# Two-row pieces: two images share the partitions, half-height matmuls in the first stage, and no loops

### What is the reference?

```python
def dct_filter(n):
    v = jnp.arange(n, dtype=jnp.float32)[:, None]
    j = jnp.arange(n, dtype=jnp.float32)[None, :]
    f = jnp.cos(jnp.pi * (0.5 + j) * v / n) / jnp.sqrt(jnp.float32(n))
    return f * jnp.where(v != 0, jnp.sqrt(2.0), 1.0)

def reference(x):
    g = x.reshape(16, 32, 8, 128, 128)
    m = jnp.mean(g, axis=(2, 3, 4), keepdims=True)
    s = jnp.var(g, axis=(2, 3, 4), keepdims=True)
    n = ((g - m) / jnp.sqrt(s + 1e-5)).reshape(x.shape)
    y = jnp.einsum('bchw,vw->bchv', n, dct_filter(128))
    return x + jnp.einsum('bchv,kh->bckv', y, dct_filter(128))
```

### What was edited?

The loops of all engines become straight code for all 512 groups. A partition now holds two neighbouring rows of an image, so that an image fills 64 partitions and two images share the 128; a DMA piece is 1 KB. Stage 1 sums over 64 partitions: per pair of images, once for each of the two rows of a partition (`e`) and each image (`i`), with the DCT matrix split accordingly, and image 0 goes to one bank of `t_ps`, image 1 to the other. The columns of the result come out in an order (`f`, `i`, `k`) in which stage 2 gives two rows per partition again. ScalarE's copy interleaves the two images. The corner correction spans all partitions, with a factor of zero on all but two. The statistics keep their form. The core of the diff:

```diff
+ROWS = 2
+HALF = P // ROWS
+DUOS = IMAGES // ROWS
...
-    groups_in = x.rearrange("b (g c) h w -> (b g) h c w", c=IMAGES)
-    pairs_out = out.rearrange("b (q c) h w -> (b q) h c w", c=PAIR * IMAGES)
+    assert groups % RING == 0
+    groups_in = x.rearrange("b (g d i) (p e) w -> (b g) (i p) d (e w)", d=DUOS, i=ROWS, e=ROWS)
+    pairs_out = out.rearrange("b (q d i) (p e) w -> (b q) (i p) d (e w)", d=PAIR * DUOS, i=ROWS, e=ROWS)
+    dct_rows_in = dct_t.rearrange("(p e) k -> p (e k)", e=ROWS)
...
-        def over_steps(engine, step, first=-STATS_AHEAD):
-            for j in range(first, RING):
-                step(0, j)
-            if iterations > 2:
-                with engine.Fori(1, iterations - 1) as it:
-                    for j in range(RING):
-                        step(it, j)
-            for j in range(RING + RESIDUAL_LAG):
-                step(iterations - 1, j)
...
+            def load(g):
+                s = slot(g)
+                if s % PAIR == 0 and inside(g - RING):
+                    sp.wait_ge(stored[s // PAIR], turn(g) * 16)
+                sp.dma_start(x_ring[:, s, :].rearrange("p (d w) -> p d w", d=DUOS),
+                             groups_in[g]).then_inc(loaded[s], 16)
+
+            def store(g):
+                s = slot(g) // PAIR
+                sp.wait_ge(out_done, g // PAIR + 1)
                 sp.dma_start(
-                    pairs_out[it * (RING // PAIR) + j // PAIR],
-                    x_ring[:, s * PAIR:(s + 1) * PAIR, :].rearrange("p g (i w) -> p (g i) w", w=P),
+                    pairs_out[g // PAIR],
+                    x_ring[:, s * PAIR:(s + 1) * PAIR, :].rearrange("p g (d w) -> p (g d) w", d=DUOS),
                 ).then_inc(stored[s], 16)
...
+            def take_mean_off(g):
+                s, b = slot(g) - 1, g // BATCH % 2
+                corner = x_ring[:, s:s + PAIR, 0:COLS:ROWS * P]
+                shift = dc_shift[:, b, s % BATCH:s % BATCH + PAIR]
+                dve.wait_ge(added, g + 1)
+                nc.vector.tensor_tensor(corner, corner, shift.unsqueeze(2).broadcast_to([P, PAIR, DUOS]),
                                         ALU.add).then_inc(out_done, 1)
...
+            for e in range(ROWS):
+                nc.vector.tensor_copy(dct_split[:, e, :, :],
+                                      dct_by_rows[:, e, :].rearrange("p (k f) -> p f k", f=ROWS)).then_inc(
+                                          dct_split_done, 1)
...
+                    into = t_sb[:, g % T_RING, :].rearrange("p (n i k) -> p i n k", i=ROWS, k=HALF)[:, bank, :, :]
+                    nc.scalar.activation(into, t_ps[g % 2][:, cols].rearrange("p (n k) -> p n k", k=HALF),
                                          ACT.Identity).then_inc(t_copied, 1)
...
-            def stage1(it, j):
-                s = slot(j)
-                pe.wait_ge(loaded[s], (it + j // RING + 1) * 16)
-                for i in range(IMAGES):
-                    bank = i // (BANK // P)
-                    if i % (BANK // P) == 0 and inside(it, j - 2):
-                        pe.wait_ge(t_copied, 2 * (it * RING + j - 2) + bank + 1)
-                    cols = slice(i * P, (i + 1) * P)
-                    last = nc.tensor.matmul(t_ps[j % 2][:, cols], x_ring[:, s, cols], dct[:, :],
-                                            start=i % (BANK // P) == 0, stop=True, skip_group_check=True)
-                    if (i + 1) % (BANK // P) == 0:
-                        last.then_inc(t_done, 1)
-
-            def stage2(it, j):
-                if inside(it, j - 2):
-                    pe.wait_ge(added, it * RING + j - 1)
-                for i in range(IMAGES):
-                    bank = i // (BANK // P)
-                    if i % (BANK // P) == 0:
-                        pe.wait_ge(t_copied, 2 * (it * RING + j) + bank + 1)
-                    cols = slice(i * P, (i + 1) * P)
-                    last = nc.tensor.matmul(y_ps[j % 2][:, cols], t_sb[:, j % T_RING, cols], dct[:, :],
-                                            start=i % (BANK // P) == 0, stop=True, skip_group_check=True)
+            def stage1(g):
+                s = slot(g)
+                pe.wait_ge(loaded[s], (turn(g) + 1) * 16)
+                for d in range(DUOS):
+                    for e in range(ROWS):
+                        for i in range(ROWS):
+                            if d == 0 and e == 0 and inside(g - 2):
+                                pe.wait_ge(t_copied, 2 * (g - 2) + i + 1)
+                            rows = slice(i * HALF, (i + 1) * HALF)
+                            cols = slice((d * ROWS + e) * P, (d * ROWS + e + 1) * P)
+                            last = nc.tensor.matmul(
+                                t_ps[g % 2][:, i * BANK + d * P:i * BANK + (d + 1) * P], x_ring[rows, s, cols],
+                                dct_split[rows, e, :, :].rearrange("p f k -> p (f k)"),
+                                start=d == 0 and e == 0, stop=e == ROWS - 1, skip_group_check=True)
+                            if d == DUOS - 1 and e == ROWS - 1:
+                                last.then_inc(t_done, 1)
+
+            def stage2(g):
+                if inside(g - 2):
+                    pe.wait_ge(added, g - 1)
+                pe.wait_ge(t_copied, 2 * g + 2)
+                t = t_sb[:, g % T_RING, :].rearrange("p (n m) -> p n m", m=P)
+                for d in range(DUOS):
+                    for f in range(ROWS):
+                        n = d * ROWS + f
+                        last = nc.tensor.matmul(y_ps[g % 2][:, n * P:(n + 1) * P], t[:, n, :], dct[:, :],
+                                                start=n % (BANK // P) == 0, stop=True, skip_group_check=True)
                 last.then_inc(y_done, 1)
 
-            def step(it, j):
-                if inside(it, j):
-                    stage1(it, j)
-                if inside(it, j - STAGE2_LAG):
-                    stage2(it, j - STAGE2_LAG)
-
-            pe.wait_ge(dct_loaded, 16)
-            over_steps(pe, step)
+            def step(g):
+                if inside(g):
+                    stage1(g)
+                if inside(g - STAGE2_LAG):
+                    stage2(g - STAGE2_LAG)
+
+            pe.wait_ge(dct_loaded, 16 * (1 + ROWS))
+            pe.wait_ge(dct_split_done, ROWS)
+            for g in range(0, groups + RESIDUAL_LAG):
+                step(g)
```

More of the change, by code:

```diff
@@ L63, in build @@
     groups = x.shape[0] * x.shape[1] // IMAGES
-    iterations = groups // RING
-    assert groups % RING == 0 and iterations >= 2
-    groups_in = x.rearrange("b (g c) h w -> (b g) h c w", c=IMAGES)
-    pairs_out = out.rearrange("b (q c) h w -> (b q) h c w", c=PAIR * IMAGES)
+    assert groups % RING == 0
+    groups_in = x.rearrange("b (g d i) (p e) w -> (b g) (i p) d (e w)", d=DUOS, i=ROWS, e=ROWS)
+    pairs_out = out.rearrange("b (q d i) (p e) w -> (b q) (i p) d (e w)", d=PAIR * DUOS, i=ROWS, e=ROWS)
+    dct_rows_in = dct_t.rearrange("(p e) k -> p (e k)", e=ROWS)
     dc_of_ones = float(dct_rows(P)[0].astype(np.float64).sum() ** 2)
@@ L83, in build @@
         dct = sbuf("dct", [P, P], F32)
+        dct_by_rows = sbuf("dct_by_rows", [P, ROWS, P], F32)
+        dct_split = sbuf("dct_split", [P, ROWS, ROWS, HALF], F32)
+        corner_scale = sbuf("corner_scale", [P, 1], F32)
         parts = COLS // 256
@@ L105, in build @@
         dct_loaded = sem("dct_loaded")
+        dct_split_done = sem("dct_split_done")
+        corner_ready = sem("corner_ready")
         bn_done = sem("bn_done")
@@ L118, in build @@
         block = ctx.enter_context(nc.Block())
-        def over_steps(engine, step, first=-STATS_AHEAD):
-            for j in range(first, RING):
-                step(0, j)
-            if iterations > 2:
-                with engine.Fori(1, iterations - 1) as it:
-                    for j in range(RING):
-                        step(it, j)
-            for j in range(RING + RESIDUAL_LAG):
-                step(iterations - 1, j)
-        def inside(it, j):
-            return not isinstance(it, int) or 0 <= it * RING + j < groups
@@ L133, in slot, with inside, turn, chain_batch @@
[L133 to L140, removed]
+        def inside(g):
+            return 0 <= g < groups
+        def slot(g):
+            return g % RING
+        def turn(g):
+            return g // RING
+        def chain_batch(g):
+            return (g + CHAIN_AHEAD) // BATCH * BATCH, (g + CHAIN_AHEAD) % BATCH
@@ L142, in _ @@
         @block.sync
         def _(sp):
-            def load(it, j):
-                s = slot(j)
[L146 to L153, removed]
+            def load(g):
[4 more added lines that the diff above has]
+                             groups_in[g]).then_inc(loaded[s], 16)
@@ L154, in store @@
+            def store(g):
+                s = slot(g) // PAIR
+                sp.wait_ge(out_done, g // PAIR + 1)
                 sp.dma_start(
-                    pairs_out[it * (RING // PAIR) + j // PAIR],
```

(112 more changed lines are left out.)

### What did one profiled run look like?

How to read it: one execution, slowest core, us unless ns; L and a number is a source line. 1 busy time by engine, 2 the same in 40 slices (tenths; PEclk the granted TensorE clock), 3 DMA queues, 4 the chain that set the end, 5 groups by cost and what they waited for, 6 DMA issues and landing times.

```text
span 1928.0 us, 43032 instructions
## 1 busy us (share of the span) xinstructions
PE 1854.3 (96%) x16384; PEld 1851.5 (96%) x16384; DVE 1358.6 (70%) x2432; ACT 625.5 (32%) x1089; POOL 51.2 (3%) x132
## 2 busy tenths in 40 slices
PE   4999999999999999999999999999999999999998
PEld 4999999999999999999999999999999999999998
DVE  7777767777676776767767677676776767767763
ACT  1333333333333333333333233333333333333332
POOL 0000000000000000000000000000000000000000
PEclk8999999999999999999999999999999999999999
DMA  9999989999999999999999999999999999999965
GB/s 277 312 315 309 296 252 294 286 286 296 266 293 268 295 292 266 297 265 295 293 279 295 262 292 294 268 295 263 294 296 262 295 265 296 294 263 293 294 191 154
DMA packets 1061174, 539.62 MB, mean 280 GB/s; under 512 B 12304, under 2 KB 1061008, under 8 KB 1061008
## 3 DMA queue, kind: packets, MB, share of 16 engines
q1 hardware_dynamic: 1061008, 536.99, 98.3%
HBM read 268.50 MB, written 268.44 MB: 278 GB/s over the span
## 4 chain that ended last, share of the span: by engine, by line
PE 96%; issue 2%; SPq 1%; DMA 0%; DVE 0%; ACT 0%
PE t_ps L310 48%; PE y_ps L323 48%; SPq L148 1%; DMA x_ring<-x_dram 0%; DVE x_ring L232 0%; DVE part_stats L181 0%; ACT t_sb L271 0%; SPq L167 0%; ACT root L280 0%; DVE x_ring L241 0%; DVE var L208 0%
## 5 line engine op out<-in xcount | busy, mean ns | idle before, releaser
L310 PE MATMUL t_ps<-dct,x_ring 128*128 128x128 f32 x8192 | 1015.2, 278 | 48.1 <-issue 42.1
L232 DVE SCALAR_TENSOR_TENSOR x_ring<-y_ps,rstd,x_ring 128x1024 f32<-128x1024 f32 x512 | 657.0, 1283 | 546.7 <-PE y_ps L323 546.7
L323 PE MATMUL y_ps<-dct,t_sb 128*128 128x128 f32 x8192 | 1003.8, 276 | 18.5 <-ACT t_sb L271 18.5
L310 PEld LDWEIGHTS t_ps<-dct,x_ring 128*128 128x128 f32 x8192 | 970.9, 195 | 50.5 <-issue 50.5
L271 ACT ACTIVATE t_sb<-t_ps 128x512 f32<-128x512 f32 x1024 | 611.0, 597 | 1247.8 <-PE t_ps L310 1247.8
L323 PEld LDWEIGHTS y_ps<-dct,t_sb 128*128 128x128 f32 x8192 | 961.8, 193 | 18.7 <-ACT t_sb L271 18.7
L181 DVE BATCH_NORM_STATS2 part_stats<-x_ring 128x6 f32<-128x512 f32 x1024 | 653.8, 680 | 12.4 <-DMA x_ring<-x_dram 12.4
L289 POOL PARTITION_ALL_REDUCE total_of_means<-sum_of_means x64 | 25.5, 399 | 1110.8 <-DVE sum_of_means L193 1110.8
L289 POOL PARTITION_ALL_REDUCE total_of_spreads<-sum_of_spreads x64 | 25.5, 399 | 713.1 <-DVE sum_of_spreads L205 713.1
L241 DVE TENSOR_TENSOR x_ring<-x_ring,dc_shift 1x16 f32<-1x16 f32 x256 | 40.3, 158 | 0.2
L280 ACT ACTIVATE root<-var 128x8 f32<-128x8 f32 x64 | 13.3, 208 | 43.9 <-DVE var L208 43.9
(11 more groups left out here) (4 smaller groups left out, 0.4 us busy)
## 6 DMA issues: line engine op xcount, KB each, us to landing
x_ring<-x_dram SPq DMA_DIRECT2D x512, 512.0 KB, 7.2
out_dram<-x_ring SPq DMA_DIRECT2D x256, 1024.0 KB, 6.2
dct<-dct_dram SPq DMA_DIRECT2D x1, 64.0 KB, 1.8
```

What stands on the lines that cost most here:

```text
L232: nc.vector.scalar_tensor_tensor(out=x_ring[:, s, :], in0=y_ps[j % 2][:, :], scalar=rstd[:, b, s % BATCH:s % BATCH + 1], in1=x_ring[:, s, ...
L310: last = nc.tensor.matmul(t_ps[j % 2][:, cols], x_ring[:, s, cols], dct[:, :], start=i % (BANK // P) == 0, stop=True, skip_group_check=True)
L323: last = nc.tensor.matmul(y_ps[j % 2][:, cols], t_sb[:, j % T_RING, cols], dct[:, :], start=i % (BANK // P) == 0, stop=True, skip_group_ch ...
```

### How fast was the old version?

| what | value |
|---|---|
| time, median of 3 runs | 1933.18 us (1931.65 to 1937.39) |
| profiled execution, its own time | 1929.86 us |
| span of the profiled execution | 1928.0 us |
| PE (matmul) busy | 96% of the span, 16384 records |
| PEld (weight load) busy | 96%, 16384 records |
| DVE busy | 70% |
| ACT busy | 32% |
| DMA packets, rate | 1061174, mean 280 GB/s |
| granted TensorE clock, mean | 0.984 |

### What was expected?

The prediction took TensorE to bound the kernel: 1933 us less 42 us of issue waits made 1891 us, and 1 us less for a late load gave 1890 us, range 1878 to 2080 us.

### Faster or slower?

The kernel now needs 6.8% more time.

| what | before | after |
|---|---|---|
| time, median of 4 runs each | 1933.24 us (1931.65 to 1937.39) | 2064.51 us (2064.16 to 2065.24) |
| profiled execution, its own time | 1929.86 us | 2065.24 us |
| span of the profiled execution | 1928.0 us | 2063.4 us |
| DMA packets | 1061174 | 537119 |
| granted TensorE clock, mean | 0.984 | 0.995 |

The changed kernel is slower: ratio 1.0676, 95% interval 1.0657 to 1.0694. That is 131.3 us more.

The account below looks back on a forecast made before the run.

Parts of the forecast that it names:

- The step that failed: Stage 1: 16 matmuls over 64 partitions replace 8 over 128 per group; side by side, they keep 1.78 us per group.
- strongest way to slower: TensorE: each change between half and full rows drains the array, 1024 times, 171 us in all; slower overall had chance 0.47.
- that rival: TensorE array drains at changes between half and full rows: 167 ns each, 171 us in all; slower overall had 0.47.
- The loops' price: TensorE at loop turns: straight code removes all 13 issue waits, 42.1 us in total.
- the sum: Whole kernel: 1933 - 42 = 1891 us, and 1 us less for the late load.
- a late load: Last term of the whole kernel's sum: 1 us less for the late load.
- the case with drains: Whole kernel if TensorE's array drains at all 1024 height changes: 2061 us; slower overall had chance 0.47.
- straight code brings no waits for instructions: TensorE instruction fetching: straight code should keep up, although stage 1 doubles its instructions.
- the residual: Residual work: keeps its size, as do stage 2 and the evictions.
- 1 KB pieces: DMA: 1 KB pieces halve the packets, but DMA isn't the bound.

### Why was the prediction wrong?

The prediction put 1890 us as the likeliest time, with a range of 1878 to 2080 us that holds the 2064.51 us measured, and leaned to faster by 0.48 to 0.47. It was wrong in the direction: the change made the kernel 131 us slower. Writing out the loops alone gave back 68.7 us; the half-height stage took some 198 us (2064.51 against the 1866.79 us of the kernel before without its loops).

**The main cause.** TensorE pays 0.19 to 0.20 us each time it goes from matmuls over 64 partitions to matmuls over 128, or back, and the changed kernel does so twice per group, about 1024 times. With every stage over 128 partitions and the rest of the change kept, the kernel took 1864.83 us; with both stages over 64 partitions 1869.97 us (these two kernels compute something other than the reference); with half as many changes of height and the full computation 1965.64 us; and with all of them 2064.51 us. The first and the last differ by 199.7 us, 195 ns per change. The trace shows what this is made of: no weight load starts for 0.13 us after those of the last stage have ended, so that the first matmul comes 0.10 us late, and its weight load, which otherwise runs beneath the matmuls of the stage before, costs another 101 ns. The Trainium skill, TensorEngine Tiling (Array Packing), section Key Properties, says that changing the tiling mode, not just the tile, drains TensorE. The trace agrees: going between the two halves of the array costs nothing (with all matmuls over 64 partitions 1796 records pass in 100 us, twice the 898 of the kernel before), going between half and full height costs 195 ns.

**The step that failed** is the one that added nothing for stage 1: "if the halves run side by side is the stage unchanged at 1.78 us per group". The condition held, and was not enough. The halves run side by side, and the weights load at the double rate (every 55.7 ns with all matmuls over 64 partitions). But the stage isn't unchanged even so, because its start and its end are now changes of height: the two stages start 1.98 us apart, where they had started 1.79 us apart. The prediction named this as its strongest way to slower and judged it the less likely case.

**The price of that rival**, that the array drains at each change of height, was put at 167 ns (a matmul record lasts 278 ns and follows the last by 111), 171 us in all. It measured 195 ns and about 200 us. The prediction took the whole of it for the running out of the matmuls. In the trace that part is only about 0.10 us, and the weight load that comes out of hiding, which the prediction left out, is the other 0.10 us. The profile models the ends of matmuls, so the length of a record was no measure of the running out.

**The loops' price** was taken as 42.1 us, the 13 waits of TensorE at the turns of the loop. It is 68.7 us: the kernel before, with its loops written out and nothing else changed, went from 1935.48 to 1866.79 us. TensorE stands idle for 2.65 to 4.14 us at a turn. Behind eleven of the thirteen turns the matmuls that follow are slow: behind the longest wait the granted clock is 0.51 (1.2 GHz), and in the kernel without loops it is 1.00 over the whole stretch from 200 to 1800 us. This costs 21.4 us more in the profile. So the base for the sum was some 25 us too high. The 1 us taken off for a late load has no row behind it: TensorE's one wait for a load took 6.0 us before and 6.8 us after.

**That the 2061 us named for the case with drains lies next to the 2064.51 us measured is a coincidence** of these two: the price of the drains was taken some 29 us too small, and the gain from the loops 27 us too small. The two errors cancel.

**What held:** TensorE bounds the kernel before and after; straight code brings no waits for instructions in TensorE's matmuls, with half as many matmul records again; the residual (1284 against 1283 ns) keeps its length; and 1 KB pieces show no effect, as the kernel with 512-byte pieces and no loops took 1866.79 us and the one with 1 KB pieces and no changes of height 1864.83 us, with ratios to the kernel before whose intervals overlap (0.9630 to 0.9662 and 0.9620 to 0.9652).

### What carries over to other kernels?

In this kernel (float32, 128 columns) half-height matmuls cost next to nothing when both halves of the array are kept busy, but a change between half and full height costs something: count the changes, price each at about 0.2 us, and group stages so that there are few of them, or give all stages one height. Here half height brought TensorE nothing in return, and the fastest kernel with the full computation is the one before with its loops written out (1866.79 us). And when a bound TensorE stands still for some microseconds at the turns of a loop, the price is the wait plus the slow matmuls that can follow it: compare the pace of the records in the stretch with the waits and the pace in one without.

### What did the hardware show that was not expected?

- The drain costs the same in both directions (the stages start 1.98 us apart either way) and appears in no list of waits. It shows in the distance between stages, in the weight loads' share (93% where the matmuls have 99%), and in the first matmul record of a stage, 373 ns where the median is 272.
- The slower matmuls behind the turns of the loop cost half as much as the waits themselves (21.4 beside 42.1 us), although the clock fell behind only eleven of the thirteen.
- The DMA queues were busy for 101.1% of 16 engines' span with 512-byte pieces in the straight form of the kernel before, and for 92.7% with 1 KB pieces at the same pace of the kernel. A share at 100% did not make them the bound: with 512-byte pieces TensorE waited for a load once, for 5.3 us, at the start. The page's line on the queue of each, first with 512-byte pieces and then with 1 KB:

```profile
q1 hardware_dynamic: 1061008, 536.99, 101.1%
```

```profile
q1 hardware_dynamic: 536880, 537.12, 92.7%
```
